# Setup split and woven into the first two turns; first expert's loads requested from inside the last turn

## The edit

The loads of the setup are split: 8 of them, then the first rows of x, then the other 9 under a semaphore of their own. The setup block keeps the sum of absolute weights, the combined k/v weights, the scaling of the global projection weights and `tern_scale`. The casts and the angle tables go into the front of sequence 0 behind the copy of `xT1`, the ternary weight behind the q/k norm, the scaling of the local weights behind the front, the two Sin calls with their table loads behind the Square on ScalarE. `set_up_rest` becomes a woven stage of turn -1. In the last turn, ahead of the store of `s_out`, SyncE requests the first expert's weights behind the last routing, and the rows of steps 0 and 1 behind the last scatter; TensorE's first expert instructions wait on the PSUM banks, and GpSimd waits for the last stores itself.

```diff
@@ -184,6 +184,7 @@
 WHEN = {
+    "series": 20, "series_exp": 21, "gamma": 28, "gamma_exp": 29, "by_gamma": 34,
...
@@ -547,11 +549,9 @@
                           (LOCAL, attend_local), (FRONT, front))
-                weave(*[stage(t + off, (b + off) % 2) for off, stage in stages if runs(t, off)])
-            turn(-2, 0)
-            if set_up_rest is not None:
-                set_up_rest()
-            for t in range(-1, 2):
+                more = [set_up_rest()] if set_up_rest is not None and isinstance(t, int) and t == -1 else []
+                weave(*[stage(t + off, (b + off) % 2) for off, stage in stages if runs(t, off)], *more)
+            for t in range(-2, 2):
...
@@ -583,23 +584,26 @@
                 sp.dma_start(dst, src).then_inc(later_in, 16)
-            load(lru_raw[:, :, :], a["lru_logs"].rearrange("p (a k) -> p a k", a=2))
-            load(zT[:, 0, :], a["c_time"])
+            def load_rest(dst, src):
+                sp.dma_start(dst, src).then_inc(rest_in, 16)
...
             load(tmp[0][:, 0:KT, :], a["ffn_wT"].rearrange(kxn, p=P))
-            load(ident[:, :], a["c_ident"])
+            load(wqkv[0][:, :, 0:D], a["L0_attn_g_wq"].rearrange(kxn, p=P))
...
                 load(normw[:, b, :], a[f"norm{b + 1}T"])
-            load(small[:, :], a["c_small"])
-            load(upto[:, :], a["c_upto"])
-            load(wqkv[0][:, :, 0:D], a["L0_attn_g_wq"].rearrange(kxn, p=P))
-            load(wqkv[1][:, :, 0:D], a["L0_attn_l_wq"].rearrange(kxn, p=P))
-            load(wqkv[1][:, :, D:NQK], a["L0_attn_l_wk"].rearrange(kxn, p=P))
-            load(wqkv[1][:, :, NQK:NQKV], a["L0_attn_l_wv"].rearrange(kxn, p=P))
-            load(rope[:, :, :, :, :], a["c_rope"].rearrange("p (a b t d) -> p a b t d", a=2, b=2, t=T))
-            load(had[:, :, :], a["c_had"].rearrange(kxn, p=P))
+            load(ident[:, :], a["c_ident"])
+            sp.dma_start(x_in[:, :, :], rows(a["x"], 0)).then_inc(x_loaded.sem, 16)
+            load_rest(lru_raw[:, :, :], a["lru_logs"].rearrange("p (a k) -> p a k", a=2))
+            load_rest(zT[:, 0, :], a["c_time"])
+            load_rest(had[:, :, :], a["c_had"].rearrange(kxn, p=P))
+            load_rest(rope[:, :, :, :, :], a["c_rope"].rearrange("p (a b t d) -> p a b t d", a=2, b=2, t=T))
+            load_rest(small[:, :], a["c_small"])
+            load_rest(upto[:, :], a["c_upto"])
+            load_rest(wqkv[1][:, :, 0:D], a["L0_attn_l_wq"].rearrange(kxn, p=P))
+            load_rest(wqkv[1][:, :, D:NQK], a["L0_attn_l_wk"].rearrange(kxn, p=P))
+            load_rest(wqkv[1][:, :, NQK:NQKV], a["L0_attn_l_wv"].rearrange(kxn, p=P))
@@ -621,12 +625,12 @@
                     sp.wait_ge(xn_ready.sem, xn_ready.at(s - 1))
-                alone(sp)
-                sp.dma_start(x_in[:, :, :], rows(a["x"], s)).then_inc(x_loaded.sem, 16)
+                    alone(sp)
+                    sp.dma_start(x_in[:, :, :], rows(a["x"], s)).then_inc(x_loaded.sem, 16)
...
                         rest_of_loads()
-                        sp.wait_ge(setup_p, 1)
+                        sp.wait_ge(setup_p, P_ZEROS)
@@ -653,6 +657,8 @@
                 yield WHEN["store_s"]
+                if isinstance(s, int) and s == NSEQ - 1:
+                    first_expert()
@@ -660,23 +666,38 @@
                 return iter(())
+
+            def load_weights(e, b):
+                sp.dma_start(w1[b][:, :, :], w1_rows(e)).then_inc(w_loaded.sems[b], 16)
+                sp.dma_start(w2[b][:, :, :], w2_rows(e)).then_inc(w_loaded.sems[b], 16)
+
+            def load_slots(n, nb):
+                sp.dma_start(rows_in[nb][:, :, :], slot_rows(slots, n)).then_inc(rows_loaded.sems[nb], 16)
+
+            def first_expert():
+
+                sp.wait_ge(route_ready.sem, route_ready.at(NSEQ - 1))
+                load_weights(0, 0)
+                sp.wait_ge(skip_ready.sem, skip_ready.at(NSEQ - 1))
+                sp.wait_ge(scattered.sem, scattered.at(NSEQ - 1))
+                load_slots(0, 0)
+                load_slots(1, 1)
             pipeline(sp, front, gating, nothing, nothing, nothing, nothing, back, recur)
-
-
-            sp.wait_ge(scattered.sem, scattered.at(NSEQ - 1))
...
                 sp.wait_ge(stored.sem, stored.at(NSEQ - 1))
+
...
                     sp.wait_ge(down_made.sem, down_made.at((e - 1) * STEPS - 1))
-                sp.dma_start(w1[b][:, :, :], w1_rows(e)).then_inc(w_loaded.sems[b], 16)
-                sp.dma_start(w2[b][:, :, :], w2_rows(e)).then_inc(w_loaded.sems[b], 16)
+                if came(e):
+                    load_weights(e, b)
...
                         sp.wait_ge(down_taken.sem, down_taken.before(n, lag=2))
-                    sp.dma_start(rows_in[nb][:, :, :], slot_rows(slots, n)).then_inc(rows_loaded.sems[nb], 16)
+                    if came(n, 2):
+                        load_slots(n, nb)
...
@@ -811,6 +832,9 @@
+            for stored in (x1_stored, s_stored):
+                pool.wait_ge(stored.sem, stored.at(NSEQ - 1))
+
@@ -839,7 +863,7 @@
             pe.wait_ge(setup_in, 16 * N_LOAD)
-            pe.wait_ge(setup_p, 8)
+            pe.wait_ge(setup_p, P_ONES)
@@ -990,6 +1014,8 @@
                     yield TICK[f"had{n}"]
+                    if n == 0 and not came(s):
+                        pe.wait_ge(rest_in, 16 * N_REST)
...
@@ -1065,10 +1095,18 @@
+            def free_of_turns(b):
+
+                last = sum(NSEQ for n, _ in BANK_USES[b])
+                pe.wait_ge(work_taken[b], last)
+
...
                 pe.wait_ge(rows_loaded.sems[nb], rows_loaded.at(n, nb))
+                if not came(n):
+                    free_of_turns(0)
+                    free_of_turns(1)
...
@@ -1117,13 +1159,20 @@
-            act.wait_ge(setup_in, 16 * N_LOAD)
-            f(lru_raw[:, :, :], lru_raw[:, :, :], ACT.Exp).then_inc(setup_a, 1)
-            act.wait_ge(setup_v, V_ANGLE)
-            f(sinT[:, :, :], sinT[:, :, :], ACT.Sin).then_inc(setup_a, 1)
-            f(cosT[:, :, :], cosT[:, :, :], ACT.Sin).then_inc(setup_a, 1)
             act.preload_act_table_set("natural_log_exp_and_others")
+            act.wait_ge(setup_p, P_EPS)
             act.wait_ge(setup_v, N_SETUP_V)
+
+            def set_up_theta():
+                act.wait_ge(rest_in, 16 * N_REST)
+                f(lru_raw[:, :, :], lru_raw[:, :, :], ACT.Exp).then_inc(setup_a, 1)
+                act.wait_ge(setup_p, N_SETUP_P)
+
+            def set_up_turns():
+                act.wait_ge(setup_v, V_ANGLE)
+                f(sinT[:, :, :], sinT[:, :, :], ACT.Sin).then_inc(setup_a, 1)
+                f(cosT[:, :, :], cosT[:, :, :], ACT.Sin).then_inc(setup_a, 1)
+                act.preload_act_table_set("natural_log_exp_and_others")
@@ -1151,6 +1200,8 @@
                 f(rot[:, :, :], qk[:, :, :], ACT.Square).then_inc(sq_ready[kind].sem, 1)
+                if kind == 0 and not came(s):
+                    set_up_turns()
@@ -1212,6 +1263,8 @@
                 f(xT[:, 0, :], bank("xT0")[:, :], ACT.Copy).then_inc(taken("xT0"), 1)
+                if not came(s):
+                    set_up_theta()
@@ -1251,10 +1304,13 @@
                 f(lg[:, 4], lg[:, 3], ACT.Exp).then_inc(logit_e.sem, 1)
+
             def set_up_rest():
+                yield WHEN["series_exp"]
...
                 f(su[:, 4:6], su[:, 4:6], ACT.Exp, scale=-1.0).then_inc(later_a, 1)
+                yield WHEN["gamma_exp"]
@@ -1338,8 +1394,6 @@
             v.wait_ge(setup_in, 16 * N_LOAD)
-            v.wait_ge(setup_p, 14)
-            v.wait_ge(setup_a, 1)
@@ -1352,36 +1406,46 @@
                 step(ts(x, x, float(np.float32(3.1415925)), float(np.float32(-3.1415925)), ALU.min, ALU.max))
-            reduce_angle(theta, sc[:, 0:KT, 0])
-            for k in range(KT):
-                step(ts(sinT[:, k, :], zT[:, 0, :], lru_raw[:, 1, k:k + 1], None, ALU.mult))
-            reduce_angle(sinT[:, :, :], attnT[:, :, :])
-            step(ts(cosT[:, :, :], sinT[:, :, :], float(np.pi / 2), None, ALU.add))
-            reduce_angle(cosT[:, :, :], attnT[:, :, :])
-            assert n_done[0] == V_ANGLE, n_done
-
-            assert step(ts(tmp[1][:, 0:KT, :], tmp[0][:, 0:KT, :], -1.0, None, ALU.mult)) == V_ANGLE + 1
+
+            step(ts(tmp[1][:, 0:KT, :], tmp[0][:, 0:KT, :], -1.0, None, ALU.mult))
             assert step(tt(tmp[1][:, 0:KT, :], tmp[1][:, 0:KT, :], tmp[0][:, 0:KT, :], ALU.max)) == V_ABS
-
-
-            step(v.tensor_copy(ident_bf[:, :], ident[:, :]))
-            step(v.tensor_copy(ident_h[:, :], ident[:, :]))
-            step(v.tensor_copy(upto_bf[:, :], upto[:, :]))
-            step(v.tensor_copy(tokid[:, :], small[:, 2 * E:2 * E + T]))
...
                 step(v.tensor_copy(wqkv[0][:, k, D:NQKV], work[0][:, k * P:(k + 1) * P]))
-            for b in range(2):
+            for k in range(KT):
+                step(ts(wqkv[0][:, k, :], wqkv[0][:, k, :], normw[:, 0, k:k + 1], None, ALU.mult))
```

(70 more changed lines are left out.)

## The computation

```python
# layer 0: two attentions (global latent with k/v through a 64-wide latent; local, window 64), 16 heads of 16
s = x_n + global_attn(rmsnorm(x_n, w1)); s = s + local_attn(rmsnorm(s, w2))   # rope, then q/k norm, softmax
g = silu(quantize_4bit(x_n @ Hadamard) @ ternary(weight).T)
x = x + s * g
# layer 1: a complex linear recurrence over tokens, and 8 experts with capacity
lam = exp(-exp(nu_log) + 1j * exp(theta_log));  h = lam * h + gamma * (B @ x_t);  s = Re(C @ h) + D_skip * x
idx = argmax(softmax(t @ Wr)); tokens over an expert's capacity of 2560 stay as they are
f = relu(ein @ W1[e]) @ W2[e]          # 256 -> 1024 -> 256, per expert
x = x + s * silu(f)
```

## Where the time went without the edit

| what | value |
|---|---|
| time before, median of 3 runs | 5013.04 us (5006.64 to 5018.07) |
| profiled execution's own time / span | 5007.29 us / 5005.4 us |
| PE busy, share of the span | 4242.3 us, 85% |
| DVE busy, share | 3058.9 us, 61% |
| ACT / POOL busy | 2319.8 us / 2275.5 us |
| PE busy in 0 to 37.5 us of the span | 3.29 us |
| PE busy in 37.5 to 78 us | 18.66 us |
| PE busy in 160 to 3735 us | 2976.35 us, granted clock 0.90 |
| PE busy in 3735 to 3797 us | 29.11 us |
| PE busy in 3797 to 3818 us | 7.00 us, granted clock 0.59 |
| PE busy in 3818 to 5005 us | 1145.68 us, granted clock 0.99 |

### One profiled run, no edit

The page is one execution under the profiler, slowest core; times in us unless marked ns, Lnnn a source line. Parts: engine busy times, 40 slices in busy tenths (PEclk is TensorE's granted clock), DMA queues, the critical chain, the costliest instruction groups (busy, mean ns, idle before and its releaser), DMA issues. The chain is left out here.

```text
span 5005.4 us, 82260 instructions
## 1 busy us (share of the span) xinstructions
PE 4242.3 (85%) x25352; PEld 2454.0 (49%) x25352; DVE 3058.9 (61%) x5652; ACT 2319.8 (46%) x5098; POOL 2275.5 (45%) x2578
## 2 busy tenths in 40 slices
PE   4788888888888888888888888888867999999997
PEld 2444444444444444444444444444444666666665
DVE  4577676766667676767666676767653343434333
ACT  3555454555555554545455555555421333333333
POOL 1344454444444444544444444444442555554554
PEclk8898898989889898989898898989878999999999
DMA  9200000000000000000000000000003444444442
GB/s 294 63 26 27 23 27 23 22 23 22 31 23 22 23 31 23 27 23 22 23 25 29 23 22 27 27 23 27 18 26 102 133 132 129 131 123 114 126 128 74
DMA packets 238021, 279.53 MB, mean 56 GB/s; under 512 B 33549, under 2 KB 216911, under 8 KB 237520
## 3 DMA queue, kind: packets, MB, share of 16 engines
q1 hardware_dynamic: 202192, 197.48, 12.9%
q0 software_dynamic: 35328, 75.89, 5.6%
HBM read 167.43 MB, written 126.75 MB: 59 GB/s over the span
## 5 line engine op out<-in xcount | busy, mean ns | idle before, releaser
L1182 ACT ACTIVATE probs_all<-score 128x384 f32<-128x384 f32 (+2 forms) x2560 | 1112.0, 503 | 1083.3 <-PE score L919 1081.2
L750 POOL TENSOR_SCALAR_AFFINE_SELECT probs_all<-probs_all 128x512 f32<-128x512 f32 x1024 | 730.3, 713 | 1870.2 <-ACT probs_all L1182 1811.0
L946 PE MATMUL work<-probs_all,v_sb 128*32 128x192 f32 (+4 forms) x8192 | 683.2, 403 | 113.4 <-issue 94.9
L919 PE MATMUL score<-qT,kT 64*128 64x384 f16 (+2 forms) x2560 | 573.3, 363 | 227.6 <-ACT probs_all L1182 220.1
L919 PEld LDWEIGHTS score<-qT,kT 64*128 64x128 f16 x2560 | 160.4, 94 | 737.4 <-ACT probs_all L1182 376.1
L871 PE MATMUL work<-wo,attnT 128*128 128x256 f32 x1024 | 303.7, 449 | 107.3 <-DVE attnT L1467 107.3
L757 POOL TENSOR_SCALAR_AFFINE_SELECT probs_all<-probs_all 128x512 f32<-128x512 f32 (+1 forms) x512 | 343.9, 672 | 66.2
L946 PEld LDWEIGHTS work<-probs_all,v_sb 128*32 128x32 f32 x8192 | 169.0, 111 | 337.7 <-issue 274.4
L1025 PE MATMUL work<-zT,bT 128*128 128x512 f32 x512 | 277.8, 681 | 53.4 <-DVE xT L1507 53.0
L871 PEld LDWEIGHTS work<-wo,attnT 128*128 128x128 f32 x1024 | 217.2, 223 | 166.1 <-issue 121.7
L1104 PE MATMUL work<-ropetmps,probs_all 128*128 128x256 f32 x1280 | 281.4, 380 | 4.9 <-DVE probs_all L1790 2.9
(11 more groups left out here) (261 smaller groups left out, 8263.1 us busy)
## 6 DMA issues: line engine op xcount, KB each, us to landing
slots<-zeros SPq DMA_DIRECT2D x72, 520.0 KB, 9.1
x_in<-in_x SPq DMA_DIRECT2D x32, 512.0 KB, 4.3
x<-in_x SPq DMA_DIRECT2D x32, 512.0 KB, 3.8
kept_x<-x SPq DMA_DIRECT2D x32, 512.0 KB, 2.9
kept_s<-s_out SPq DMA_DIRECT2D x32, 512.0 KB, 3.0
xn<-slots SPq DMA_DIRECT2D x20, 520.0 KB, 4.1
qk<-slots SPq DMA_DIRECT2D x20, 520.0 KB, 4.0
qT<-in_W SPq DMA_DIRECT2D x8, 1024.0 KB, 6.9
```

What stands on the lines that cost most here:

```text
L750: tri = pool.affine_select(out=pr[:, :, 0:P], in_=pr[:, :, 0:P], compare_op=ALU.is_ge, fill=0.0, base=0, pattern=[[0, GH], [1, P]], channe ...
L919: mm(score[c % 3][:, 0:heads * w].rearrange("p (h w) -> p h w", h=heads), kT[kind][rows_, kb, g // 2, :], qT[kind][rows_, at:at + heads, k ...
L946: last = mm(bank(name)[32 * j:32 * j + 32, kb * P:kb * P + w], v_sb[2 if kind else b][:, kb, 2 * (g // 2) + j % 2, :], pr[:, j, :], start= ...
L1182: f(pr[:, h0:h0 + 2 * heads - 1:2, :], score[chunk % 3][:, 0:heads * w].rearrange("p (h w) -> p h w", h=heads), ACT.Exp, scale=HD ** -0.5) ...
```

## Expected

The prediction took serial waits of TensorE, the engine with most busy time, at the start and the step into the experts as the bound: 24 + 15 = 39 us off 5013 gives 4974 us, range 4962 to 4992.

## On the chip

Faster: a run takes 0.75% less time than it did.

The kernel takes 4976.23 us (median of 6 runs, 4974.86 to 4989.19) beside 5014.27 us of the kernel before in the same comparison (6 runs, 5006.64 to 5031.64). The ratio is 0.9925, with a 95% interval of 0.9913 to 0.9938, which makes 37.6 us (31 to 44); the plain difference of the two medians is 38.04. The profiled execution took 4976.68 us, with a span of 4974.6 us.

What follows compares the result with a forecast made beforehand.

Steps and rivals of the forecast that it cites:

- the start: Setup through turn -1: serial waits taken out there make the kernel 24 us faster.
- the step into the experts: From the recurrence's last addition into the first expert: 13 us of wait and 2 us of low clock go, together 15 us.
- Start of the first statistics: Setup: the first sequence's statistics, at 37.47 before, start 23.5 us earlier, near 14.
- blocks of work that leave VectorE's path: Setup: angle block 15.2 us, ternary block 3.2 us, casts and local scaling (estimate, 2 us) leave the path to the statistics.
- fewer loads awaited: Setup: fewer loads are awaited ahead of the first statistics, estimated at 3 us.
- Spill of the angles: VectorE, first sequence: some 16 us of angles and casts in the 11.98 us Hadamard wait; 4 us spill onto the quantization.
- Ternary block: VectorE, first sequence: the moved block falls into a wait for ScalarE and costs about 0.5 us.
- The gamma chain: Turn -1, ahead of the softmax: TensorE no longer waits 6.07 us for ScalarE; the woven chain costs perhaps 1 us.
- 13 us of wait: Step into the experts: with rows and weights there, the first row transposes follow the last bank's release, 13 us saved.
- 2 us from the clock: Step into the experts: TensorE stays busy, so fewer products run at the low clock, 2 us more saved.
- the way to the other side: Long loop: granted clock 0.89 instead of 0.90 adds some 33 us; with longer spill 5025 us; slower had chance 0.02.

## Review

### Why the prediction was right

**The main cause.** The change made the kernel 37.6 us faster (ratio 0.9925, 0.9913 to 0.9938) by taking out idle time at two serial places: with the split and woven setup alone the kernel was 22.6 us faster (16 to 30), with the earlier requests for the first expert alone 16 us (10 to 22), and within these intervals the two add up to the whole. In the traces the start gives 22.2 us and the step into the experts 17.35. The prediction said 39 us, 24 and 15, and 4974 us against 4976.23 measured. That the sum came so near is in part luck: the start was put some 2 us too high and the step some 2 us too low.

**Start of the first statistics: 23.5 us predicted, 23.97 measured, by terms that were off both ways.** The predicted sum was blocks of work that leave VectorE's path (20.4 us, with the estimates) and fewer loads awaited (3 us, an estimate). In the trace the awaited loads land at 7.41 instead of 12.69 us, 5.3 us earlier. The stretch from there to the statistics shrinks from 24.78 to 6.09, 18.7 us, less than 20.4: before, VectorE did the casts, about 1 us, while TensorE made the sum of absolute weights; without them the same time shows as a wait of 2.24 us instead of 1.24. And the first operation on the weights takes 1.11 us instead of 0.43, beside a memset of GpSimd that ran from 4.71 to 8.23. The memset rather than the loads seems to set when this operation ends: in five profiles with the new setup it began between 7.09 and 7.41 and always ended at 8.51 to 8.52.

**Spill of the angles: a mis-sized term.** The prediction put 16 us of work into the 11.98 us in which VectorE waited for the Hadamard product, and expected 4 us to spill. The quantization moved by 17.59 us where the statistics moved by 23.97, so 6.4 spilled. What was wrong was to add up durations from a stretch in which GpSimd was idle. In the new place GpSimd's first two rope products ran from 29.52 to 33.07 us, and two operations of VectorE between 29.64 and 33.62 took 2.00 and 1.94 instead of 0.69. With GpSimd's products held back until the angles were done, both took 0.69 and the quantization began 2.55 us earlier, which leaves a spill of 3.9 beside the 4 that were said. The hiding itself was real: with the angles put back ahead of the statistics VectorE again waited 11.33 us for TensorE, and the statistics of the third sequence came 8.6 us later.

**Ternary block.** The prediction gave it 0.5 us beside ScalarE's work. The time on VectorE from the q/k norm to the next operation on `qx` grew from 4.23 to 4.61 us, so it cost 0.4.

**The gamma chain.** The prediction took back the 6.07 us in which ScalarE was held ahead of the first softmax, less 1 us for the chain in its new place. In the trace the first Exp on scores follows the first product by 0.40 instead of 6.03 us. With the chain put back between the turns the third statistics came 5.9 us later: the net gain was 5.9 where 5 was said. Some of the 5.9 is a lower granted clock in that stretch (0.78 against 0.84, 2.7 us of TensorE's time), and it is not shown whether the wait or chance brought it.

**Whole start.** The third statistics start 22.19 us earlier in the traces, and the timed runs with the new setup alone give 22.6; 24 was said. This mark has a wander of its own: with the old setup it stood at 147.93 us in one kernel's profile and at 146.06 in another's, at granted clocks of 0.80 and 0.87 in the 60 us before it. So the miss of the whole start is no larger than that wander, while the larger spill of the angles is clear of it: the quantization started at 38.82 to 38.89 us in three profiles that had the angles beside GpSimd's products.

**Step into the experts: right mechanism, clock gain undersized.** The prediction had 13 us of wait and 2 us from the clock. The transposes start 13.96 us earlier relative to the last addition to `s_out`, and not 13: they don't even need that addition, they start 0.27 us ahead of it, since in the kernel it frees another PSUM bank than those they write. The clock gave 3.4: transposes and up products of the first step take 16.79 us from first start to first down product instead of 20.18, at a granted clock of 1.00 in their first 8 us instead of 0.51. Before, TensorE had stood idle for 13.79 us ahead of them; now it comes to them without a pause.

**The loop.** The prediction named the granted clock in the unchanged loop as the way to the other side. In the pair of profiles it did cost 9 us: the shift was 22.19 us at the third statistics and 13.18 at the 63rd. But by the runs at hand it belongs to the executions and not to the change. From the third to the 63rd statistics the loop took 3521.4 us in the profile before, 3530.4 after, and in five variants with the same loop code 3520.4 to 3535.4. The fixed points at both places give 22.2 + 17.35 = 39.5 us, the timed runs 37.6 (31 to 44), so no loss of 9 us is seen in them, though the interval leaves room for a few us. The kernel with the new setup alone showed the same loss in its profile and yet was 22.6 us faster when timed. The profile before (5007.29 us) lies 7 us under the median of its runs (5014.27); a pair of profiles alone would have said 30.8 us. What makes one execution's clock in the loop better than another's stays open.

### What to carry to other kernels

Setup work that only later stages need becomes cheap if each engine does it where it waits for another; look for that wait in the engine's own timeline, and put no more there than it holds: here 18.4 us of work went into a wait of 12, and 6.4 of it showed. When a block is moved on VectorE, look at what GpSimd does in the new place: the block's durations from a stretch where GpSimd was idle are too short. At a change of stage request weights and inputs as soon as their buffers and rows are final, and let the consumer wait on the PSUM bank that it writes rather than on the whole stage. Here this took out a wait of 14 us, and with it the 3.4 us that the first products behind the wait cost at the lower clock.

### What the runs showed of the hardware

- Some operations of VectorE and GpSimd hold each other up. Two operations of 128x1024 f32 from SBUF to SBUF, 0.69 us alone, took 2.00 and 1.94 us beside GpSimd's products, each ending 0.55 us behind the end of one of them (the first product took 1.57 us from 29.52), and GpSimd's second product took 2.01 us. With the two apart the operations took 0.69 and each product 1.56 to 1.57, in the same stretch of transfers. Not every operation is held: moved behind the angles, GpSimd's first product stretched a TENSOR_SCALAR of 128x2 to 0.97 instead of 0.17 us, while beside the second a RECIPROCAL of 128x2 took its 0.17 and two TENSOR_SCALAR that read PSUM took their 0.88 together. The Trainium skill ("SBUF — State Buffer", section "SBUF: two separate sides") says that one pair of ports is shared by the two engines as "an exclusive lock, not a bandwidth split", and that engines and transfers don't contend; both agree with these rows.
- A memset of GpSimd (128x4096 f16, 4.71 to 8.23 us) goes with the same effect: an operation of 128x512 f32 took 1.11 instead of 0.43 us. In five profiles it began at 7.09 to 7.41 us, took 1.42 to 1.11 and ended at 8.51 to 8.52 each time, 0.3 us behind the memset. No run has the memset elsewhere.
- The same loop with the same instruction counts took 3520.4 to 3535.4 us in seven profiles; stretches of two sequences took 109.6 us at a granted clock of 0.94 and 111.4 us at 0.91. An effect under some 10 us of 5000 is better read at a fixed point early in the trace than from a few times, and even there a mark at 147 us stood 1.9 us apart in two profiles of the same setup.
